# A selective-scan layer with a routed linear layer: one conv tap, the skip product and 4 of 64 scalings per chunk made on VectorE

## What was changed

VectorE adds the first of the four conv taps in the `turn` bank (job `K`), and TensorE makes three. VectorE makes `D * xc` for each block in a new buffer `xd`, which TensorE transposes into the `y` banks; before, TensorE multiplied `xc` by a diagonal of `D`. Of the 64 blocks of `v` that are made in a chunk, VectorE makes four instead of ScalarE. There are seven decay buffers instead of six. The tables are new, with the lag of the sum over states 12 units instead of 10. In the routed layer one bias matmul covers two batches and goes ahead of the products, and a tile's row index is set one tile earlier. The tables below are shown in part.

```diff
-NDA = 6
+NDA = 7
...
-        conv_diag = sb("conv_diag", [P, ND, KC, P])
-        skip_diag = sb("skip_diag", [P, ND, P])
+        conv_diag = sb("conv_diag", [P, ND, KC - 1, P])
+        xd = sb("xd", [P, T])
...
-N_PIECES = {"T": 1, "X": 2, "C": 4, "P": 4, "B": 1, "D": 1, "Y": 1, "O": 4, "Z": 2, "U": 1}
+N_PIECES = {"T": 1, "X": 2, "C": 3, "P": 4, "B": 1, "D": 1, "Y": 1, "O": 4, "Z": 2, "U": 1}
+XD = {9: 0, 12: 1, 13: 2, 14: 3}
 SKIP = {
-    11: 0, 12: 1, 13: 2, 14: 3}
+    12: 0, 13: 1, 14: 2, 15: 3}
 SUM_LATE = {
-    15: (0, 1, 2, 3, 4), 17: (5, 6, 7, 8), 20: (9, 10), 21: (11,)}
-LAG = 10
+    15: (0, 1, 2, 3)}
+LAG = 12
...
 Y_OUT = {
-    10: (0, 1, 2), 13: (3,)}
+    11: (0, 1, 2, 3)}
...
+    0: [("K0", 1)], 4: [("C0", 1)], 6: [("K1", 1)], 8: [("C1", 1)], 10: [("K2", 1)], 14: [("C2", 1), ("K3", 1)],
...
+V_OUT = {7: 3, 17: 0, 43: 1, 46: 0}
...
-            for k in range(GATHER_AHEAD):
+            for k in range(GATHER_AHEAD + 1):
                 set_row(k, 0, k)
...
             def tile(k, turn_of, i, before, after):
                 if after >= GATHER_AHEAD:
-                    set_row(k + GATHER_AHEAD, turn_of + (i + GATHER_AHEAD) // GB, (i + GATHER_AHEAD) % GB)
                     gather(k + GATHER_AHEAD, (i + GATHER_AHEAD) % GB)
                 scatter(k, i)
+                if after > GATHER_AHEAD:
+                    ahead = i + GATHER_AHEAD + 1
+                    set_row(k + GATHER_AHEAD + 1, turn_of + ahead // GB, ahead % GB)
...
-                act.wait_ge(filled[what], count(job, k))
+                act.wait_ge(tapped if what == "C" else filled[what], count(job, k))
...
-                    if j < G * NCH:
+                    if j < G * NCH and n % ND not in [m for a, m in V_OUT.items() if a // ND == n // ND]:
                         scale_u(j, n % ND)
...
-                    last = nc.tensor.matmul(dst[:], conv_diag[:, d, i, :], xr[:, d, i:i + T], start=(i == 0), stop=end)
+                    last = nc.tensor.matmul(dst[:], conv_diag[:, d, i, :], xr[:, d, i + 1:i + 1 + T], start=(i == 0),
+                                            stop=end)
...
-            def skip(c, m):
-                wait(pe, y_out, NT * (c - 1) + m + 1)
-                for d in range(ND):
-                    last = nc.tensor.matmul(y[m][:, P * d:P * (d + 1)], xc[c % 2][:, d, P * m:P * (m + 1)],
-                                            skip_diag[:, d, :], start=(d == 0), stop=False)
+            def skip(c, d):
+                wait(pe, y_out, NT * c)
+                pe.wait_ge(xd_done, ND * c + d + 1)
+                for m in range(NT):
+                    last = nc.tensor.matmul(y[m][:, P * d:P * (d + 1)], xd[:, P * m:P * (m + 1)], eye[:],
+                                            start=(d == 0), stop=False, is_transpose=True)
                 last.then_inc(skip_done, 1)
...
-                for b in range(BATCH):
-                    o = po[i % 2][b // 2][:, DM * (b % 2):DM * (b % 2 + 1)]
-                    for h in range(NM):
-                        nc.tensor.matmul(o, gT[i % 2][:, h, P * b:P * (b + 1)], w_ffn[:, bass.ds(e, 1), h, :],
-                                         start=(h == 0), stop=False)
-                    last = nc.tensor.matmul(o, ones_row, b_ffn[:, bass.ds(e, 1), :], start=False, stop=True)
-                    if b % 2:
-                        last.then_inc(g_mult, 1)
-                    if b == 1 and after > 0:
+                for pair in range(2):
+                    both = po[i % 2][pair][:, :].rearrange("p (b o) -> p b o", b=2)
+                    nc.tensor.matmul(both, ones_row, b_ffn[:, bass.ds(e, 1), :].broadcast_to([1, 2, DM]), start=True,
+                                     stop=False)
+                    for b in (2 * pair, 2 * pair + 1):
+                        for h in range(NM):
+                            last = nc.tensor.matmul(both[:, b % 2, :], gT[i % 2][:, h, P * b:P * (b + 1)],
+                                                    w_ffn[:, bass.ds(e, 1), h, :], start=False,
+                                                    stop=(b % 2 == 1 and h == NM - 1))
+                    last.then_inc(g_mult, 1)
+                    if pair == 0 and after > 0:
                         transposes(k + 1, i + 1)
...
+                if what == "K":
+                    dve.wait_ge(filled["C"], count(job, k))
+                    nc.vector.scalar_tensor_tensor(src[:], xr[:, d, 0:T], cw[:, d, 0:1], src[:], ALU.mult,
+                                                   ALU.add).then_inc(tapped, 1)
+                    return
...
+            def skip_term(c, d):
+                dve.wait_ge(xc_done, ND * c + d + 1)
+                wait(dve, skip_done, ND * c + d)
+                nc.vector.tensor_scalar(xd[:], xc[c % 2][:, d, :], dsk[:, d:d + 1], None, ALU.mult).then_inc(xd_done, 1)
+
+            def scale_u(j, m):
+
+                k, s = j // G, j % G
+                dve.wait_ge(u_out, NT * k + m + 1)
+                wait(dve, bx_done, ND * (j - NV + 1))
+                nc.vector.tensor_scalar(v[j % NV][:, m, :], uT[:, m, :], bT[k % 2][:, m, s:s + 1], None,
+                                        ALU.mult).then_inc(vd_done, 1)
```

More of the change, by code:

```diff
@@ L36 @@
 AX = mybir.AxisListType
-CYCLE = ["C0", "C1", "C2", "C3", "Y0", "Y1", "XP", "Y2", "BT", "D0", "D1", "D2", "D3", "Y3", "O0", "O1", "T0", "T1",
-         "Z0", "Z1", "Z2", "Z3", "X0", "X1", "X2", "U0", "X3", "U1", "U2", "U3"]
+CYCLE = ["C0", "C1", "C2", "C3", "Y0", "Y1", "Y2", "XP", "BT", "D0", "D1", "D2", "D3", "Y3", "O0", "T0", "O1", "T1",
+         "Z0", "Z1", "Z2", "X0", "X1", "X2", "U0", "U1", "Z3", "U2", "X3", "U3"]
 NTURN = 2
 PIECES = {
[11 rows of a table removed]
-N_PIECES = {"T": 1, "X": 2, "C": 4, "P": 4, "B": 1, "D": 1, "Y": 1, "O": 4, "Z": 2, "U": 1}
[10 rows of a table added]
+N_PIECES = {"T": 1, "X": 2, "C": 3, "P": 4, "B": 1, "D": 1, "Y": 1, "O": 4, "Z": 2, "U": 1}
+XD = {9: 0, 12: 1, 13: 2, 14: 3}
 SKIP = {
-    11: 0, 12: 1, 13: 2, 14: 3}
+    12: 0, 13: 1, 14: 2, 15: 3}
 SUM_LATE = {
-    15: (0, 1, 2, 3, 4), 17: (5, 6, 7, 8), 20: (9, 10), 21: (11,)}
-LAG = 10
+    15: (0, 1, 2, 3)}
+LAG = 12
 DVE_OUT = {
[4 rows of a table removed]
[5 rows of a table added]
 Y_OUT = {
-    10: (0, 1, 2), 13: (3,)}
+    11: (0, 1, 2, 3)}
 ACT_OUT = {
[3 rows of a table removed]
[3 rows of a table added]
 STATS = {
-    37: [(2, 3), (2, 0)], 38: [(1, 0), (1, 3), (1, 2)], 40: [(1, 1), (0, 2), (0, 3)], 42: [(0, 1)], 44: [(2, 2)],
-    45: [(0, 0)], 46: [(2, 1)]}
+    18: [(2, 0)], 31: [(2, 1)], 36: [(2, 3)], 38: [(2, 2)], 40: [(1, 3)], 41: [(1, 2)], 42: [(1, 1)], 44: [(0, 2)],
+    45: [(0, 1)], 46: [(0, 3)], 47: [(0, 0), (1, 0)]}
 APPLY = {
[L85 to L91, removed]
+    3: [(0, 1)], 10: [(0, 2)], 15: [(0, 0)], 17: [(0, 3)], 51: [(2, 1)], 52: [(2, 3)], 53: [(2, 2)], 56: [(2, 0)]}
+POOL_AT = {"x1_0": 3, "x1_1": 3, "halo": 8, "log_0": 10, "log_1": 10, "u_0": 10, "u_1": 12, "root": 11, "scale": 15,
+           "weight": 15, "bias": 15}
+AGGR_AT, SP_EXP, SP_LOG = 48, 37, 40
+V_OUT = {7: 3, 17: 0, 43: 1, 46: 0}
 PARAMS = [("eye", P), ("conv_w", ND * KC), ("conv_b", ND), ("dt_b", ND), ("A_log", ND * NS), ("D", ND)]
@@ L97, in bank_of @@
 def bank_of(job):
-    return CYCLE.index(job) % NTURN
+    return CYCLE.index(job.replace("K", "C")) % NTURN
 def jobs_in_order():
@@ L123, with by_dve @@
 LAST_IN = [[(job, k) for job, k in jobs_in_order() if bank_of(job) == i][-1] for i in range(NTURN)]
+def by_dve(j):
+    return len(V_OUT) * (j // G) + sum(n // ND + 1 < j % G for n in V_OUT)
 def parts(tile, names):
@@ L292, in sandwich @@
         halo_set = sem("halo_set")
+        tapped = sem("tapped")
         sp_exp = sem("sp_exp")
@@ L297, in sandwich @@
         v_done = sem("v_done")
+        vd_done = sem("vd_done")
         bx_done = sem("bx_done")
@@ L302, in sandwich @@
         hc_done = sem("hc_done")
+        xd_done = sem("xd_done")
         skip_done = sem("skip_done")
@@ L348, in sandwich @@
         N_W, N_ROUTE = 5, 3
-        N_SET = ND * KC + ND + 2
+        N_SET = ND * (KC - 1) + 2
         BACK_BY = (0, 4, 5)
@@ L513, in halo @@
                 pool.wait_ge(filled["C"], ND * k)
+                pool.wait_ge(tapped, ND * k)
                 if k % PER:
@@ L698, in leave @@
                     if k:
-                        act.wait_ge(v_done, NT * (G * k - 1) + d + 1)
+                        act.wait_ge(v_done, NT * (G * k - 1) - by_dve(G * k) + d + 1)
+                        wait(act, vd_done, by_dve(G * k))
                     nc.scalar.copy(uT[:, d, :], src[:]).then_inc(u_out, 1)
@@ L938, in turn_v @@
                 j = G * c + g
-                pe.wait_ge(v_done, NT * (j + 1))
+                pe.wait_ge(v_done, NT * (j + 1) - by_dve(j + 1))
+                wait(pe, vd_done, by_dve(j + 1))
                 wait(pe, scan_done, unit - 1)
@@ L1013, in _ @@
                         sum_states(c, n - LAG)
-                    if c == 0 and n < 2:
-                        piece("C0", 2 + n, 1)
```

(16 more changed lines are left out.)

## The program it belongs to

```python
# x: (4, 2048, 256); D_INNER 512, D_STATE 16, D_CONV 4; all float32
xr, z = split(layernorm(x) @ in_proj_w.T)
xc = silu(depthwise_conv(xr, conv_w, causal, 4 taps) + conv_b)
dt_in, B, C = split(xc @ x_proj_w.T)              # 16, 16, 16 wide
dt = softplus(dt_in @ dt_proj_w.T + dt_proj_b)
h[t] = exp(dt[t] * A) * h[t-1] + dt[t] * B[t] * xc[t]    # per channel and state
y = sum_over_states(h * C) + xc * D
out = (y * silu(z)) @ out_proj_w.T + layernorm(x)
x1 = x + layernorm(layernorm(out) * ln_w + ln_b)
# routed layer: the position alone selects one of 8 tiles (W, b)
x2 = x1 + layernorm(W[idx] @ layernorm(x1) + b[idx])
```

## The kernel as it stood

| | |
|---|---|
| median of three runs | 2121.95 us (2117.84 to 2127.59) |
| the profiled execution, its span | 2115.32 us, 2113.5 us |
| TensorE matmuls busy | 1982.9 us, 94% of the span |
| ScalarE busy | 1774.6 us, 84% |
| VectorE busy | 1730.7 us, 82% |
| GpSimd busy | 1677.4 us, 79% |
| mean granted TensorE clock | 0.981 |

### Its profile

How to read it: one execution, slowest core, us unless ns; L and a number is a source line. 1 busy time by engine, 2 the same in 40 slices (tenths; PEclk the granted TensorE clock), 3 DMA queues, 4 the chain that set the end, 5 groups by cost and what they waited for, 6 DMA issues and landing times. The chain is left out here.

```text
span 2113.5 us, 37780 instructions
## 1 busy us (share of the span) xinstructions
PE 1982.9 (94%) x12100; PEld 1471.7 (70%) x12101; DVE 1730.7 (82%) x2461; ACT 1774.6 (84%) x2880; POOL 1677.4 (79%) x945
## 2 busy tenths in 40 slices
PE   7889999999999999999999999999999997958997
PEld 4567777777777777777777777777777776745654
DVE  5788888888888888888888888988888888865665
ACT  2898889989999998989999989998998888745664
POOL 0498797969798888878897969798888889773766
PEclk9999999999999999999999999999999999988998
DMA  2111111121112121021212111212111021312221
GB/s 86 42 45 46 41 43 46 40 61 46 61 41 66 46 61 43 29 76 36 71 41 68 39 62 42 65 41 66 42 61 38 28 66 36 120 57 67 98 98 47
DMA packets 75871, 116.78 MB, mean 55 GB/s; under 512 B 12901, under 2 KB 38001, under 8 KB 75393
## 3 DMA queue, kind: packets, MB, share of 16 engines
q1 hardware_dynamic: 67442, 97.61, 14.6%
q0 software_dynamic: 8240, 16.81, 2.4%
HBM read 100.72 MB, written 20.99 MB: 58 GB/s over the span
## 5 line engine op out<-in xcount | busy, mean ns | idle before, releaser
L565 POOL TENSOR_TENSOR hb<-hb,cc 128x2048 f32<-128x2048 f32 x255 | 1159.7, 4551 | 88.7 <-DVE hb L1160 55.4
L1160 DVE TENSOR_TENSOR_SCAN hb<-dA,state,bx 128x512 f32<-128x512 f32 x768 | 952.6, 1268 | 157.0 <-PE bx L942 152.5
L723 ACT ACTIVATE dA<-dt,neg_a 128x512 f32<-128x512 f32 x1024 | 733.0, 716 | 75.4 <-DVE hb L1160 67.9
L732 ACT ACTIVATE v<-uT,bT 128x512 f32<-128x512 f32 x1020 | 724.8, 711 | 0.0
L942 PEld LDWEIGHTS bx<-params,v 128*128 128x128 f32 x4096 | 477.5, 142 | 319.8 <-issue 176.3
L942 PE MATMUL bx<-params,v 128*128 128x128 f32 x4096 | 624.6, 277 | 44.5 <-ACT v L732 23.7
L957 PE MATMUL y<-params,hb 128*128 128x128 f32 x4080 | 594.7, 274 | 22.8 <-POOL hb L565 22.8
L957 PEld LDWEIGHTS y<-params,hb 128*128 128x128 f32 x4080 | 476.2, 142 | 27.3 <-POOL hb L565 27.3
L1160 DVE TENSOR_TENSOR_SCAN hb<-dA,bx 128x512 f32<-128x512 f32 x256 | 303.8, 1210 | 67.3 <-PE bx L942 63.2
L893 PE MATMUL turn<-xr,conv_diag 128*128 128x512 f32 x512 | 245.9, 599 | 0.9 <-issue 0.8
L558 POOL COPY state<-hb 128x4 f32<-128x4 f32 x192 | 36.2, 189 | 169.2 <-DVE hb L1160 169.1
(11 more groups left out here) (170 smaller groups left out, 2137.5 us busy)
## 6 DMA issues: line engine op xcount, KB each, us to landing
cc<-c_scratch SPq DMA_DIRECT2D x256, 256.0 KB, 3.2
xf<-in_x SPq DMA_DIRECT2D x17, 512.0 KB, 4.0
xb<-in_x SPq DMA_DIRECT2D x15, 512.0 KB, 4.9
x_rows<-ob SPq DMA_DIRECT2D x15, 512.0 KB, 3.2
xc<-in_ffn_w SPq DMA_DIRECT2D x1, 2048.0 KB
out<-dt,row POOLq DMA_INDIRECT x92, 2.4
w_in<-in_in_w SPq DMA_DIRECT2D x1, 1024.0 KB, 7.8
w_out<-in_out_w SPq DMA_DIRECT2D x1, 512.0 KB, 5.4
```

Source lines behind the costliest of these rows:

```text
L565: nc.gpsimd.tensor_tensor(hb[:, g % HB], hb[:, g % HB], cc[:, j % NCC:j % NCC + 1, :].broadcast_to([P, ND, T]), ALU.mult).then_inc(hc_done, 1)
L723: nc.scalar.activation(dA[:, unit % NDA, :], dt[c % 2][:, d, :], ACT.Exp, scale=neg_a[:, d, g:g + 1]).then_inc(da_done, 1)
L732: nc.scalar.activation(v[j % NV][:, m, :], uT[:, m, :], ACT.Copy, scale=bT[k % 2][:, m, s:s + 1]).then_inc(v_done, 1)
L1160: nc.vector.tensor_tensor_scan(hb[:, g % HB, n % ND, :], dA[:, unit % NDA, :], bx[unit % 2][:], state[:, n:n + 1] if c % PER else 0.0, ALU ...
```

## A guess before measuring

TensorE was taken to bound the chunk loop, with VectorE becoming equal after the change; 60 us off the loop and perhaps 5 us off the routed stage gave 2,057 us, range 2,020 to 2,108.

## Timing with the edit

The edit cost 5.2% of the run time.

The changed kernel takes 2235.0 us (median of four runs, 2227.23 to 2238.87) against 2124.26 us for the kernel before (median of four here): 1.052 of its time, 95% interval 1.048 to 1.056. It is 111 us slower. The profiled execution took 2234.29 us, its span is 2232.5 us, and the mean granted TensorE clock is 0.959.

What follows compares the result with a forecast made beforehand.

Steps and rivals of the forecast that it cites:

- TensorE bounds the loop: Chunk loop before the change: TensorE sets the pace, busy 957.7 of 980 us (97.7%), so work taken from it shortens the loop.
- The price of the products: VectorE's 128 new SBUF products, priced by no row: taken at 0.4 to 0.67 us each, 51 to 86 us.
- The tap, priced at 43 us: VectorE gains 64 conv taps at 0.668 us, the rate of its other two-operand bank reads: 43 us.
- The way to slower: Tap between TensorE and ScalarE, VectorE without slack: 1.5 us more waiting per chunk than saved gives 2,146 us; slower 0.10.
- TensorE's 92 us less: Chunk loop: TensorE loses 61 us of conv matmuls and 31 us of skip product, 92 us in all, 5.8 us per chunk.
- A loop at 96 to 97% of the busier engine: Chunk loop, about 1,740 us before, takes 1,650 to 1,695 us with TensorE and VectorE about equal, 45 to 90 us less.
- 5 were forecast for the routed stage: Routed stage: half as many bias matmuls over the same columns and rows set earlier may give back 5 us.
- the forecast took 60 us off the loop: Chunk loop: from a saving of 45 to 90 us, 60 us was taken.

## Review

### Why the prediction was wrong

**The main cause.** VectorE's 128 new products read SBUF and write SBUF, and as written they wait, inside their own duration, for the two-input instruction that GpSimd has under way. In the changed kernel 92 of the 128 began during such an instruction and ended 0.28 to 0.29 us after one; they took 0.67 to 4.77 us. The other 36 took 0.45 to 0.49 us. Together that was 205.3 us. With reductions over an axis of length one in their place, at the same points and behind the same semaphores, each took 0.65 to 0.69 us, 85.0 us in all, and the kernel took 2103.5 us instead of 2235.0. The reductions leave out the multiplication, so that kernel does not compute the layer; it shows that without the wait 131 us are gone, more than the 111 us by which the change was slower.

The Trainium skill, page "SBUF — State Buffer", section "Who interferes with whom", has this rule: VectorE and GpSimd share one pair of SBUF ports, a tensor-by-scalar product in SBUF may take it for a faster mode, and "Whoever issues first gets the shared pair for the whole instruction". By that rule a tensor reduction on this chip does not contend. The traces agree on both: a product that begins under GpSimd's 4.5 us multiplication lasts until 0.28 to 0.29 us after its end, and the reduction takes 653 to 687 ns at every one of its 128 places.

**TensorE bounds the loop (97.7% busy): right before the change, not after it.** VectorE became the busiest, 93% against 90%, and TensorE, ScalarE's decays and GpSimd's state copies waited longer for it.

**The price of the products, 0.4 to 0.67 us each, 51 to 86 us: this is the step that failed.** No row priced them. The upper price came from operations that read a PSUM bank, and the lower one, 0.4 us, from no row; the shortest product measured took 0.452 us. The kernel before had no such product in its loop, and a wait for GpSimd, busy 85% of that loop, was put at nothing. Measured, the products took 1.6 us on average, 205.3 us in all, 119 to 154 us more than the price. The tap, priced at 43 us, cost 47.5.

**The way to slower (the tap between TensorE and ScalarE, and a VectorE without slack that holds up scans and banks; 2,146 us): right in its second half, wrong in its first.** VectorE did hold the others up, but not for the tap, and the loss was over four times the 24 us put on it. With the tap, the seven decay buffers and the other tables kept, and only the two kinds of product put back on ScalarE and TensorE, the kernel took 2094.9 us, 1.4% less than the kernel before (2126.1 us beside it). ScalarE's wait at the tap was a consequence of the products: it was 153.1 us in the changed kernel, 68.8 us with the reductions and 62.6 us with the products put back, against 63.0 us for TensorE's conv in the kernel before.

**TensorE's 92 us less: too much.** Conv was to lose 61 us and lost 53 in the run with the reductions (245.9 to 193.3); the skip product was to lose 31 and lost 27 (68.2 to 41.1). Over all, TensorE's busy time fell from 1982.9 to 1912.1 us, by 71. In the changed kernel it fell by 32 only.

**A loop at 96 to 97% of the busier engine, 1,650 to 1,695 us: not reached even without the waits, and not what its own terms give.** With 1,608 us for TensorE and at most 1,631 us for VectorE the busier engine at 97 and 96% gives 1,658 to 1,699 us. In the run with the reductions TensorE is busy 926.8 of 980 us (94.6%) and VectorE 907.5 (92.6%), with each still waiting for the other. The first start and the last start of the scans with a carried state (after the count and the durations) show where time was lost and won, for the kernel before, the changed one, the one with the reductions, and the one with both products put back:

```profile
L1160 DVE TENSOR_TENSOR_SCAN hb<-dA,state,bx x768: 1242/1272/1282, 183.4 to 1868.9; 128x512 f32<-128x512 f32 x192
```

```profile
L1201 DVE TENSOR_TENSOR_SCAN hb<-dA,state,bx x768: 1236/1265/1282, 197.9 to 1997.2; 128x512 f32<-128x512 f32 x192
```

```profile
L1203 DVE TENSOR_TENSOR_SCAN hb<-dA,state,bx x768: 1241/1267/1283, 188.8 to 1867.1; 128x512 f32<-128x512 f32 x192
```

```profile
L1195 DVE TENSOR_TENSOR_SCAN hb<-dA,state,bx x768: 1243/1264/1282, 187.6 to 1857.7; 128x512 f32<-128x512 f32 x192
```

In the changed kernel the first of these scans starts 14 us later than before and the last one 128 us later: the whole loss lies ahead of the last scan, nearly all of it in the loop. Behind it, to the end of the span, the changed kernel needs 235.3 us (2232.5 - 1997.2) where the kernel before needed 244.6: 9 us less, where 5 were forecast for the routed stage. With the reductions, the first scan starts 5 us later than before and the last one only 2 us earlier, though TensorE has 71 us less to do; the forecast took 60 us off the loop. What holds the loop at that pace, with every engine below 95%, was not isolated by a run and stays open.

### What to carry to other kernels

Before an operation is moved to VectorE, look at where its operands lie and what GpSimd does then: a one-input product from SBUF to SBUF beside a GpSimd that is busy 81% of the loop cost 1.6 us here, where an instruction that did not wait, over the same elements but without the multiplication, cost 0.66 us. Here the better place for the products was where they had been: with both put back the kernel took 2094.9 us. The price of an operation is to be taken from rows with the same kind of operands; where there is none, the range has to hold a price with such a wait in it. When one group's least, median and greatest durations lie far apart at one shape, compare its ends with those of the other engine before blaming the order of the work.

### What was not expected of the hardware

The wait does not show as idle time. It lies inside the product's duration, so VectorE's busy time rose from 1730.7 to 1954.8 us and it looks like work; the view of waits puts the loss at the tap and the scans.

The hold goes both ways. GpSimd's small state copy took 0.36 us at 1068.22 us, behind a VectorE product that had begun 0.14 us earlier. Of the 192 copies 31 took over 0.3 us, and all 31 began inside such a product. The mean of all rose from 189 ns in the kernel before to 219 ns, and is 189 again with the reductions.

TensorE's granted clock fell with the waits. Stretches around the 4.52 us product at 1050.96 us of the changed kernel:

```profile
core 0: us, PE busy (x) PEld busy (x) DVE busy (x) ACT busy (x) POOL busy (x), PEclk, DMA share, GB/s
1041.00:1048.00 7.00, 6.84 (x52) 5.57 (x51) 6.88 (x7) 7.00 (x13) 6.84 (x4) 1.00 0.03 9
1048.00:1054.70 6.70, 4.59 (x25) 2.75 (x23) 6.70 (x5) 4.93 (x9) 6.62 (x3) 1.00 0.10 39
1054.70:1061.50 6.80, 5.92 (x22) 4.81 (x23) 6.80 (x5) 3.05 (x5) 5.21 (x3) 0.50 0.17 39
```

TensorE stood idle for 2.99 us behind the product, from 1052.59 to 1055.58 us, and the third stretch was granted at 0.50, the lower level of 1.2 GHz. Over the loop's stretches the clock was 0.98 and 0.97, against 1.00 in the kernel before and 1.00 in the run with the reductions; a conv matmul record took 642 ns on average, against 599 and 602. So the stalls on VectorE went with longer work on TensorE: the same 11,624 matmul records kept it busy for 1951.0 us, against 1912.1 us with the reductions. The clock does not follow these waits alone: with both products put back it was 0.99 in the loop.
